# Entry of a mixture of experts in a fused layer: weight splits started at the last attention scores, identity transposes in TensorE's gaps, expert gates sent from one SBUF row

## The diff under test

GpSimd and ScalarE enter the mixture when the last attention scores are done, and SyncE and the rest when all but the last two steps are turned, where all waited for the last turn. GpSimd splits the first four weight blocks before it sets the zeros, and splits blocks 6 and 7 too, which ScalarE rounded before. TensorE does ten identity transposes, the last projection, four more, the first tile's turn, the halo's, the second tile's, four more, and only then the zero matmuls. VectorE takes the halo's part earlier and splits the last addition into two, the second behind the split of x. The logits are turned one product block earlier, the routing is in four parts, and ScalarE copies the turned gates behind the first full block's SiLU. The gates' trip through DRAM is gone: each row goes from its one SBUF partition to 64 partitions. The halo's gates are turned together with the others into partitions 64 to 127. ScalarE's and GpSimd's splits for the later cross attention come one block later. The arithmetic is the same.

```diff
-            for i in range(2):
+            for i in tiles:
                 part = xres[:, 2 * half + i, :]
                 last = dve.scalar_tensor_tensor(part, ps[:, y_bank(u), i * DIM:(i + 1) * DIM], r[:, i:i + 1], part, ALU.mult, ALU.add)
-            last.then_inc(y_added, 1)
+            if tiles[-1] == 1:
+                last.then_inc(y_added, 1)
...
-                        factors=lambda dve: unit_factors(dve, u), y_part=lambda dve: y_part_of(dve, u),
+                        factors=lambda dve: unit_factors(dve, u), y_part=lambda dve, i: y_part_of(dve, u, (i,)),
                         halo_part=lambda dve: halo_part_of(dve, R_HEADS - 1), halo_add=halo_add,
                         project=lambda pe: project_of(pe, u), turn_halo=turn_halo, y_added=(y_added, UNITS), yh_added=yh_added,
-                        pv_done=(pv_done, UNITS), turned=(turned, 3 * STEPS), job_done=(job_done, len(ORDER)), o_split=(o_split, UNITS))
+                        pv_done=(pv_done, UNITS), turned=(turned, 3 * (STEPS - 2)), scored=(s_done, STEPS), job_done=(job_done, len(ORDER)))
...
-        cw_rows = nc.dram_tensor("moe_cw_rows", (EXPERTS, NT), F32, kind="Internal").ap()
...
+        EARLY, MADE = 4, 8
...
-                    sp.wait_ge(cw_stored, 32)
+                    sp.wait_ge(cwf_kept, 2)
                 if q >= NG:
                     sp.wait_ge(gate_done, q - NG + 1)
                 for i in range(2):
-                    sp.dma_start(gate[i * EH:(i + 1) * EH, s, :], cw_rows[2 * q + i, :].partition_broadcast(EH)).then_inc(gate_in[s], 16)
+                    sp.dma_start(gate[i * EH:(i + 1) * EH, s, :], cwf[2 * q + i:2 * q + i + 1, :].unsqueeze(1).broadcast_to([1, EH, NT])).then_inc(gate_in[s], 16)
...
-                if u == R - 3:
-                    sp.wait_ge(cw_ready, 1)
-                    sp.dma_start(cw_rows[:, OWN:NT].rearrange("e t -> t e"), rep[0:2, TILES, :], allow_slow_non_contiguous=True).then_inc(cw_stored, 16)
-                    sp.wait_ge(cwf_kept, 1)
-                    sp.dma_start(cw_rows[:, 0:OWN], cwf[:, 0:OWN]).then_inc(cw_stored, 16)
...
             def make(u):
 
-                pool.tensor_copy(wh[:, u, :], raw_of(u)).then_inc(w_high, 1)
-                pool.wait_ge(w_high, u + 1)
-                pool.tensor_tensor(wl[:, u, :], raw_of(u), wh[:, u, :].bitcast(F32), ALU.subtract).then_inc(w_split, 1)
+                s = u % NW
+                if u >= NW:
+                    pool.wait_ge(*block_out(u - NW))
+                pool.tensor_copy(wh[:, s, :], raw_of(u)).then_inc(p_high, 1)
+                pool.wait_ge(p_high, u + 1)
+                pool.tensor_tensor(wl[:, s, :], raw_of(u), wh[:, s, :].bitcast(F32), ALU.subtract).then_inc(w_split, 1)
 
             pool.wait_ge(*rest.job_done)
-            pool.wait_ge(*rest.turned)
+            pool.wait_ge(*rest.scored)
             pool.wait_ge(S.moe_w, 16)
+            for u in range(EARLY):
+                make(u)
             pool.memset(zeros[:, :].bitcast(F32), 0.0).then_inc(zeroed, 1)
             pool.memset(lgT[:, NT:], 0.0).then_inc(zeroed, 1)
-            for u in range(EARLY):
-                make(u)
             rw = S.col("rw").rearrange("p (k e) -> p k e", k=KT)
             pool.tensor_copy(rwh[:, :, :], rw).then_inc(rw_high, 1)
             pool.wait_ge(rw_high, 1)
             pool.tensor_tensor(rwl[:, :, :], rw, rwh[:, :, :].bitcast(F32), ALU.subtract).then_inc(rw_split, 1)
             pool.wait_ge(raw_in[1], 16)
-            for u in range(EARLY, MADE):
+            for u in range(EARLY, NW):
                 make(u)
             pool.wait_ge(stats, 2)
             power_root(pool, S, slice(FIRST, ALL)).then_inc(rooted, 1)
+            pool.wait_ge(*rest.pv_done)
+            F.pool_set(pool)
+            for u in range(NW, MADE):
+                make(u)
             for u in range(MADE, BLOCKS):
...
-                pool.wait_ge(w_high, u + 1)
+                pool.wait_ge(w_high, u - MADE + 1)
...
-            act.wait_ge(*rest.job_done)
-            act.wait_ge(*rest.turned)
+            act.wait_ge(*rest.scored)
             act.activation(warm[:, 0:1], ident[:, 0:1], ACT.Sqrt)
...
-            act.wait_ge(cw_turned, 1)
-            act.activation(cwf[:, 0:OWN], ps[0:EXPERTS, ROUTE, :], ACT.Copy).then_inc(cwf_kept, 1)
-            high(MADE)
             for u in range(EARLY, BLOCKS):
                 act.wait_ge(hid_done, steady(u))
                 bias = S.col("sb1")[:, u:u + 1] if u < R else S.col("b1")[:, u - R:u - R + 1]
                 act.activation(hid(u), hid(u), ACT.Silu, bias=bias).then_inc(silu_done, 1)
-                if u < BLOCKS - AHEAD:
+                if MADE <= u + AHEAD < BLOCKS:
                     high(u + AHEAD)
+                if u == EARLY:
+                    act.wait_ge(cw_turned, 1)
+                    act.activation(cwf[:, 0:OWN], ps[0:EXPERTS, ROUTE, :], ACT.Copy).then_inc(cwf_kept, 1)
+                    act.activation(cwf[:, OWN:NT], ps[EXPERTS:2 * EXPERTS, ROUTE, 0:2], ACT.Copy).then_inc(cwf_kept, 1)
                 if u < R:
...
-            rest.y_part(dve)
+            rest.halo_part(dve)
+            rest.y_part(dve, 0)
             for t in range(FIRST):
                 x_low(t)
-            rest.halo_part(dve)
+            rest.y_part(dve, 1)
             dve.wait_ge(*rest.y_added)
             for t in range(FIRST, TILES):
                 own.step(dve.bn_stats(S.st[:, t, :], S.xres[:, t, :]))
@@ -1451,18 +1448,19 @@
                 own.step(dve.bn_aggr(S.mv[:, t, :], S.st[:, t, :]))
             own.wait()
             dve.tensor_scalar(S.var[:, FIRST:ALL], S.mv[:, FIRST:ALL, 1], EPS, None, ALU.add).then_inc(stats, 1)
-            s = S.col("sb2")
-            dve.tensor_tensor(sb2[:, :], s[:, 0:KT], s[:, KT:2 * KT], ALU.add).then_inc(sb2_made, 1)
             low(1, 0)
+            dve.wait_ge(stats, 2)
             dve.wait_ge(rooted, 2)
             newton_polish(own, dve, S.var[:, FIRST:ALL], S.root[:, FIRST:ALL], S.rstd[:, FIRST:ALL])
-            normal(FIRST)
-            normal(FIRST + 1)
+            for t in range(FIRST, TILES):
...
-                    own.link(dve.tensor_tensor(lg[:, :, :], logits, rb, ALU.add))
+                    own.step(dve.tensor_tensor(lg[:, :, :], logits, rb, ALU.add))
+                elif part == 1:
+                    own.wait()
                     own.link(dve.tensor_reduce(s5[:, :], lg[:, :, :], AX.X, ALU.max))
                     dve.tensor_tensor(lg[:, :, :], lg[:, :, :], over(s5[:, :]), ALU.subtract).then_inc(shifted, 1)
-                elif part == 1:
...
+            route(0)
             low(0, 1)
-            route(0)
+            route(1)
             low(1, 1)
-            route(1)
             route(2)
+            route(3)
...
             def turn_weights():
                 pe.wait_ge(cw_ready, 1)
+                pe.matmul(ps[EXPERTS:2 * EXPERTS, ROUTE, 0:2], rep[0:2, TILES, :], ident[0:2, 0:2], start=True, stop=True)
                 for t in range(TILES):
                     last = pe.transpose(ps[0:EXPERTS, ROUTE, t * P:(t + 1) * P], rep[:, t, :], ident[:, :])
                 last.then_inc(cw_turned, 1)
-
-            def turn_halo_weights():
-                pe.wait_ge(cwf_kept, 1)
-                pe.transpose(ps[0:EXPERTS, ROUTE, 0:2], rep[0:2, TILES, :], ident[0:2, 0:2]).then_inc(cw_turned, 1)
...
+            spin(pe, ps[:, OUT, :], ident, 10)
+            rest.project(pe)
+            spin(pe, ps[:, OUT, :], ident, 4)
+            turn(0)
+            rest.turn_halo(pe)
+            turn(1)
+            spin(pe, ps[:, OUT, :], ident, 4)
             clear_outputs()
-            rest.project(pe)
-            for t in range(FIRST):
-                turn(t)
-            rest.turn_halo(pe)
             half_hidden(0, 0)
             half_hidden(1, 0)
             logits(0)
@@ -1668,8 +1669,8 @@
             half_project(3, 0)
...
             logits(1)
             half_hidden(0, 1)
+            turn_logits()
             half_hidden(1, 1)
-            turn_logits()
             half_hidden(2, 1)
```

More of the change, by code:

```diff
@@ L154 @@
     turned: object
+    scored: object
     job_done: object
-    o_split: object
 def resample_stage(nc, block, A, S):
@@ L378, in unit_factors, with y_part_of @@
             dve.tensor_scalar(r, r, tg, None, ALU.mult).then_inc(rt_made, 1)
-        def y_part_of(dve, u):
+        def y_part_of(dve, u, tiles=(0, 1)):
             r, half = rt[:, 2 * (u % 2):2 * (u % 2) + 2], u % UPH
@@ L1175, in moe_stage @@
             sem(n) for n in ("hid_done", "silu_done", "gate_done", "high_done", "g_split", "out_done"))
-        routed, lg_kept, lg_turned, shifted, exped, cw_ready, cw_turned, cwf_kept, cw_stored = (
-            sem(n) for n in ("routed", "lg_kept", "lg_turned", "shifted", "exped", "cw_ready", "cw_turned", "cwf_kept", "cw_stored"))
+        routed, lg_kept, lg_turned, shifted, exped, cw_ready, cw_turned, cwf_kept = (
```

(37 more changed lines are left out.)

## The computation

```python
x = x + tanh(g_xattn[0]) * resampler_attention(ctx, layernorm(x))    # 8 heads of 128
x = x + tanh(g_ffn[0])   * mixture(layernorm(x))                     # the change acts at its entry
x = x + tanh(g_xattn[1]) * cross_attention(layernorm(x), ctx)        # 16 heads of 16
x = x + tanh(g_ffn[1])   * quantized_ffn_with_conv(layernorm(x))

def mixture(xf):                       # xf (tokens, 256)
    probs = softmax(xf @ router_w + router_b)        # 64 experts
    tw, ti = top_k(probs, 8); tw = tw / tw.sum(-1, keepdims=True)
    routed = sum over e of cw[:, e, None] * (silu(xf @ w1[e] + b1[e]) @ w2[e] + b2[e])   # hidden 64
    shared = sum over 2 of silu(xf @ sw1 + sb1) @ sw2 + sb2                              # hidden 512
    return routed + shared
```

## The kernel as it stood

| | |
|---|---|
| measured, 3 runs | 492.89, 512.05, 545.42 us |
| profiled execution | 493.23 us, span 491.4 us |
| PE / DVE / ACT / POOL busy | 94% / 68% / 58% / 29% of the span |
| attention's last product | starts at 259.03 us |
| first product of the mixture | starts at 265.56 us |
| mean granted clock of the eight cores | 0.986 to 0.991 |

### Its profile

The page is one execution under the profiler, slowest core; times in us unless marked ns, Lnnn a source line. Parts: engine busy times, 40 slices in busy tenths (PEclk is TensorE's granted clock), DMA queues, the critical chain, the costliest instruction groups (busy, mean ns, idle before and its releaser), DMA issues. The chain is left out here.

```text
span 491.4 us, 9270 instructions; the slowest of 8 cores (488.6 to 491.4 us)
## 1 busy us (share of the span) xinstructions
PE 461.7 (94%) x3480; PEld 430.3 (88%) x3480; DVE 332.2 (68%) x751; ACT 287.3 (58%) x582; POOL 145.0 (29%) x252
## 2 busy tenths in 40 slices
PE   7999899999999999999997989999999987997876
PEld 7588799999999999999996979999999976775764
DVE  4845667678777867777868623444665569777796
ACT  3644555555555546455553676756668747774673
POOL 1612114450212202001137065854874202000010
PEclk9999899999999999999997999999999999999999
DMA  7510121004010100000026325589655100000001
GB/s 204 186 43 2 48 92 33 1 1 140 1 33 1 33 2 1 11 1 13 1 75 169 108 76 147 186 262 246 171 188 158 42 0 2 3 1 0 2 1 43
DMA packets 13973, 33.54 MB, mean 68 GB/s; under 512 B 1999, under 2 KB 5545, under 8 KB 12393
## 3 DMA queue, kind: packets, MB, share of 16 engines
q1 hardware_dynamic: 13513, 32.56, 22.7%
q10 hardware_dynamic: 416, 0.39, 0.3%
HBM read 32.28 MB, written 0.66 MB: 67 GB/s over the span
## 5 line engine op out<-in xcount | busy, mean ns | idle before, releaser
L570 POOL COPY x_p<-x_p 128x26 f32<-128x26 f32 x64 | 11.1, 206 | 165.5 <-ACT x_p L663 165.5
L638 ACT ACTIVATE x_pth<-x_ps 128x512 fp32r<-128x512 f32 (+1 forms) x96 | 46.9, 526 | 17.8 <-PE x_ps L965 17.5
L787 DVE TENSOR_TENSOR x_ptl<-x_ps,x_pth 128x512 fp32r<-128x512 f32 (+1 forms) x96 | 50.2, 551 | 10.4 <-ACT x_pth L638 10.0
L827 DVE TENSOR_SCALAR_CACHE_REDUCE x_p<-x_ps 128x1182 f32<-128x1182 f32 x32 | 44.4, 1386 | 4.1 <-PE x_ps L977 2.5
L1508 DVE TENSOR_TENSOR moe_gl<-moe_ps,moe_gh 128x514 fp32r<-128x514 f32 x36 | 25.0, 693 | 32.1 <-ACT moe_gh L1389 32.1
L965 PE MATMUL x_ps<-all_ident,x_p 128*128 128x128 f32 x320 | 46.3, 276 | 0.1
L663 ACT ACTIVATE x_p<-x_p,x_nmx 128x1178 f32<-128x1178 f32 x32 | 40.8, 1276 | 4.6 <-DVE x_p L827 4.1
L1006 PE MATMUL x_ps<-x_pth,x_vh 128*128 128x256 f32 (+1 forms) x144 | 42.7, 296 | 0.3
L1599 PE MATMUL moe_ps<-moe_xh,moe_wh 128*128 128x258 f32 x144 | 41.2, 286 | 1.3 <-DVE moe_gl L1508 1.3
L1610 PE MATMUL moe_ps<-moe_gh,moe_wl 128*128 128x256 f32 (+1 forms) x144 | 40.8, 283 | 0.0
L1610 PE MATMUL moe_ps<-moe_gl,moe_wh 128*128 128x256 f32 (+1 forms) x144 | 40.7, 283 | 0.0
(11 more groups left out here) (451 smaller groups left out, 1503.4 us busy)
## 6 DMA issues: line engine op xcount, KB each, us to landing
moe_gate<-moe_cw_rows SPq DMA_DIRECT2D x64, 128.5 KB, 6.5
all_wraw<-in_wmoe SPq DMA_DIRECT2D x5, 1024.0 KB, 6.7
moe_raw<-in_wmoe SPq DMA_DIRECT2D x5, 1024.0 KB, 6.9
x_early<-in_wf SPq DMA_DIRECT2D x4, 512.0 KB, 9.7
x_raw_kq<-in_wkq SPq DMA_DIRECT2D x7, 256.0 KB, 4.0
x_early<-in_xc SPq DMA_DIRECT2D x1, 1562.0 KB, 11.7
all_wraw<-in_wq SPq DMA_DIRECT2D x1, 1024.0 KB, 9.8
x_raw_v<-in_wv SPq DMA_DIRECT2D x4, 256.0 KB, 6.2
```

What stands on the lines that cost most here:

```text
L638: act.activation(turn_dst(pth, x, lo, hi), turn_src(x, g), ACT.Copy).then_inc(hi_done, 1)
L787: last = dve.tensor_tensor(turn_dst(ptl, x, lo, mid), turn_src(x, g)[:, 0:mid - lo, :], turn_dst(pth, x, lo, mid).bitcast(F32), ALU.subtract)
L827: dve.tensor_scalar(p[:, w % NP, 0:3 * SN].rearrange("p (b c) -> p b c", c=SN), scores, -R_SCALE, R_BIG, ALU.mult, ALU.min, accum_out=nmx[ ...
```

## Forecast, written ahead of the run

It took the mixture as bound by TensorE, with only idle time and slow clock to win back: 1.8 + 0.6 + 0.6 + 1.2 = 4.2 us off 492.9, so 488.7 us, range 484 to 499.

## Measured

Slower: a run takes 36.4% more time than it did.

| | before | after |
|---|---|---|
| median of all runs | 503.31 us (4 runs, 492.89 to 545.42) | 673.77 us (4 runs, 673.05 to 676.55) |
| ratio after / before | | 1.3642, 95% interval 1.3595 to 1.3689 |
| profiled execution's span | 491.4 us | 674.8 us |

The runs of before above 500 us were disturbed and are left out of the ratio.

A forecast was written before the change was run, and what follows sets the result against it.

The forecast's parts named there:

- The end of the trip through DRAM brings nothing: Gates' path: the trip through DRAM holds back VectorE but not TensorE, so ending it brings nothing.
- The way to a slower kernel: Gate transfers: 64 single-partition reads don't overlap, 2.9 us each, 186 us, about 585 us in all; chance one in seven.
- The prediction's second price: Gate transfers: at about 27 GB/s for partitions of one port, 128.5 KB would take an estimated 4.8 us.
- The clock, 1.8 us: Mixture's entry: identity transposes fill TensorE's idle time, its clock doesn't fall, 18 products save 0.10 us each, 1.8 us.
- The turns and the shorter chain, 0.6 us: Before the mixture's first product: shorter tile turns, half the last addition off VectorE's chain, about 0.6 us together.
- The wait behind the routing, 0.6 us off 1.39: TensorE's 1.39 us wait for low parts behind the routing: turning the logits earlier saves about 0.6 us.
- Moving work onto the idle GpSimd: GpSimd's earlier weight splits: TensorE does not await them today, and they bring little themselves.
- The wait of the first full block, 1.2 us off 1.34: TensorE's 1.34 us wait for the first full block's low part: a lighter ScalarE saves nearly all, 1.2 us.

## Afterwards

### Why the prediction was wrong

**The main cause.** The change made the kernel 1.364 times as slow because each gate transfer reads one SBUF partition, and that source supplies only some 26 to 28 GB/s while nothing but gates travels, 30 in the mean. Each of the 32 gated blocks needs 263 kB of gates; they came in 8.8 us a block where a block took 3.0 before ((392.5 - 299.3) / 31), and 32 x 5.8 = 186 us stands against a loss of 673.8 - 673.8 / 1.3642 = 180 us. VectorE, which multiplies each block by its gates, waited 202.2 us for their DMA. With the gates read from DRAM again, and nothing else undone, the kernel took 493.2 us, 0.9975 of before. With 64 partitions as the source of the same bytes it took 493.2 us as well. With four neighbouring partitions as the source it took 709.4 us, with four that lie four apart 517.0, so the limit is shared by neighbours. By the Trainium skill, SBUF — State Buffer, section "Door 1: The DMA port swizzle", four partitions 4n to 4n+3 lie on one port with about 27 GB/s, and the next four on another; the traces agree, with 22 to 28 GB/s from one partition or four neighbours, and about four times that from four apart.

**"The end of the trip through DRAM brings nothing".** This was the step that failed: the new path of the gates was put at nothing, and it cost 180 us. That TensorE did not wait for the old trip was right, but the step counted only what was removed. What replaced it, 64 reads of one partition each, was taken as no dearer in the likely case, on the strength of no row: no transfer before read a single SBUF partition. The demand could have been read, 64 x 131.6 kB in 92 us, 92 GB/s, and it should have been set against the slowest supply in question.

**The way to a slower kernel.** It was named, with its mechanism: reads of one partition do not overlap. It got one chance in seven, and a price of 585 us, from the shortest landing of before, 2.9 us. Measured, a transfer took 8.8 / 2 = 4.4 us in sequence. That landing was of a read from DRAM and could only be a lower bound; it was used as the price. The prediction's second price, an estimate of 4.8 us a transfer from the Trainium skill's rate for one port (SBUF — State Buffer, section "Door 1: The DMA port swizzle"), was 9% off, and 64 x 4.8 = 307 us would have given 492.9 + 307 - 92 = 708 us against 673.8.

**The clock, 1.8 us.** Eighteen identity transposes in TensorE's idle time were to keep its clock up at the mixture's entry. Right in mechanism and near in size: the clock stayed at 1.00, its 2.4 GHz, and the first 18 products took 2.37 us in place of 3.98, which is 1.6 us. With the gates through DRAM and without the transposes, the clock fell to 0.66 and the kernel's ratio to before was 1.0007 in place of 0.9975; these two intervals overlap, but on the eight cores it took 134.3 to 134.7 us from the attention's last product to VectorE's last low part of the mixture without them, and 133.6 to 133.8 with them.

**The turns and the shorter chain, 0.6 us.** Shorter transposes of the normalized tokens and a shorter chain on VectorE were to bring the mixture's first product forward. They brought about 0.2 us: from the attention's last product to the mixture's first it took 6.3 us where it took 6.5 to 6.6 on seven of eight cores and 6.3 on the eighth. The transposes are shorter, 0.38 us for each of two pairs where four took 1.30, but from the attention's last product to the end of VectorE's low part of the tokens it took 6.2 us before and after (slowest core). Even the 0.2 us hang on the identity transposes: without them, the gates through DRAM, the way took 6.8 to 6.9 us.

**The wait behind the routing, 0.6 us off 1.39.** TensorE's wait there was to shrink with the logits turned earlier. It went the other way, to 2.1 us. VectorE's last multiplication of the gates took 1.38 us in place of 0.49, as GpSimd's subtraction for a further weight block, 1.26 us long, had started 0.23 us before it. By the Trainium skill, SBUF — State Buffer, section "SBUF: two separate sides", a VectorE operation with two SBUF inputs and a GpSimd operation that reads SBUF take a shared port pair for a whole instruction, and the second one waits; the trace agrees roughly, as the multiplication ended 0.35 us after the subtraction, a little less than the 0.49 us that it takes alone. With those splits held back until the routing was done, and the gates through DRAM, it took 0.49 us, TensorE waited 1.15 us, and the kernel's ratio to before was 0.9950 in place of 0.9975. These two intervals overlap as well, but the eight cores got from the attention's last product to VectorE's last low part in 131.7 to 131.8 us in place of 133.6 to 133.8. So the new order takes some 0.24 us off this wait, not 0.6. Moving work onto the idle GpSimd had been taken as free.

**The wait of the first full block, 1.2 us off 1.34.** This is the first block that runs on all tokens at once; a lighter ScalarE was to serve it sooner. The wait is gone from TensorE's timeline with the gates through DRAM, but the 1.34 us were in part spent again: behind the longer wait of 2.1 us TensorE ran with a granted clock of 0.66 from 285 to 290 us. With the splits held back 0.19 us was left of this wait, at full clock.

So of the 4.2 us forecast for the entry about 1.2 us were there (0.25% of 493), and about 2.5 us (0.5%) with the splits out of the routing's way.

### What to carry to other kernels

Price what a change puts in before what it takes out: for a DMA, divide the bytes of a period by the supply of its narrowest side, which for a broadcast from SBUF is the one group of partitions that holds the row, here 26 to 28 GB/s. A broadcast from DRAM and a source of 64 partitions both carried the same 263 kB a block in some 3 us, with VectorE waiting 4.0 and 2.9 us for gates in all; a source of four partitions from four groups still left it waiting 32.1 us. And an idle engine is not free: GpSimd's reads of SBUF belong where VectorE has no operation with two SBUF inputs on the critical chain.

### What was not expected of the hardware

- 16 DMA engines show as mostly 80% busy or more while they move 26 to 28 GB/s. The busy share says that they are held, not that they deliver; the GB/s row has to be read beside it.
- Transfers behind the gates in the same queue suffer as well: a weight block of 1 MB landed in 13.1 to 14.0 us in the median, 6.7 to 6.9 before, and SyncE's issue of a gate took 4.8 us in the median, 0.58 before.
- Four neighbouring partitions as the source gave 22 to 27 GB/s and 709.4 us, one partition 26 to 28 and 673.8 us.
- Between the waits for gates the clock fell as well: the core's mean granted clock was 0.858 after and 0.986 before. No run separates what this costs. At the lower clock before, products followed each other by 0.21 us, so a block's 24 products make an estimated 5.1 us of the 8.8 that the gates need; I take the cost as little, which is argued and not shown.
